# VectorE order in a blocked state-space mixer: hooks of the recursion at other steps, inverse products first in the coefficients, second score mask two operands later

## Chip, core and metric

One core of a Trainium2 chip runs the whole program, one launch. The metric is the device time in microseconds (us). Its engines are named as the profile does: PE (TensorE), DVE (VectorE), ACT (ScalarE), POOL (GpSimd), SP (the queue that issues the transfers).

## What is computed

One layer on x of 1 x 2048 x 128, in f32: a gated state-space mixer, then a small feed-forward net, each behind a layernorm and added to its input. The mixer's core, cut to what matters:

```python
bc = einsum('bti,oi->bto', value, W_bc).reshape(B, T, 32, 4, 32)
bc = bc / (sqrt(sum(bc * bc, axis=-1, keepdims=True)) + 1e-8)
Bz, Bx, Cz, Cx = (bc[..., i, :] for i in range(4))
def step(carry, inp):                  # per head (32), state (32), channel (8)
    S = 1 / (1 + dt_t * k_t + dt_t**2 * A)
    z = S * (z - dt_t * A * s + dt_t * Bz_t * u_t)
    s = s + dt_t * z + dt_t * Bx_t * u_t
    y = sum_n(Cz_t * z) + sum_n(Cx_t * s)
y = (y + skip * value) * silu(gate);  x = x + y @ W_out.T
```

## The kernel before

The 2048 steps are 8 blocks of 256 (NB = 8). Block 0 is written out, blocks 1 to 6 are a loop on every engine (Fori), block 7 is written out again; a feed-forward tail follows. A block is 8 chunks of L = 32 steps. A partition holds one of 4 heads x 32 states, and the free dimension 8 head groups x 8 chunks, in two halves of groups ("gh" 0 and 1).

Every engine has its own list of instructions, whose order is written by hand, and waits on semaphores. Per block, on DVE (block_steps, L1329):
- **coefficients** (L1118): eight "shears", dt x A x running product, into alpha (L1125, reading PSUM and pd); a Newton step on the inverse products pi, two operations (L1129, L1131); two products dt x pi (L1135). The running products come from a scan (L1115), which ACT turns into pd (L774), and ACT makes pi as exp(-ln pd) (L776, L783).
- **recursion** (L1138): M = 16 steps k, each 8 small operations of 128x128 (L1157 and L1161, both operands in SBUF). Ahead of chosen steps it calls "hooks": turn_values (L1164: value x dt, then a transpose; needs PE's dt_inner, L424), row_scales(b, 0) (L1172: an add and a reciprocal on the norms' roots; POOL's split_scales, L1003, and so all scaled operands wait for it), mask_scores(b - 1, 2) (L1229: the causal mask on the scores of the block before, half 1) and gated(b - 1) (L1236).
- **operands** (L1180), once for each half: 12 products of the raw projections with scales that PE spreads into PSUM (scale(b, k), L464; k = 0 to 3 for half 0, 4 to 7 for half 1) and with the recursion's Z and S. after_e, after_t and after_scale are places where other work is called: in half 1, mask_scores(b, 0) in after_e and mask_scores(b, 1) in after_t. turn_b (L1224) transposes the results, POOL adds and subtracts (L983 to L1001).

mask_scores(b, 0) needs PE's scores(b, 0, 0) and (b, 0, 1) and frees their PSUM bank for parts 2 and 3; mask_scores(b, 1) needs scores(b, 0, 3) (L524). PE mixes these with the projections of the next block, product(b + 1, 0, u) (L428), whose results ACT squares and copies out (rows_out, L831). ACT's inverse_products(b + 1) (L778) stands in ACT's list behind rows_out up to u = 5, and waits on the semaphore ec until DVE has read the old pi for the last time (the product "ps<-ps,pi" of half 1).

In block 0, PE computes d_rows(0, 1), value(0), d_rows(0, 0) (L695 to L699); ACT copies in the same order (L949 to L951); the scan waits for both copies of d_rows (d_out).

Of the kernel before, what the change touches and what calls it, by code (L numbers as in the profile page):

```python
# [24 lines left out]
ALU = mybir.AluOpType  # L25
# [11 lines left out]
L = 32  # L37
M = L // 2
TB = 256
NB = T // TB  # L40
CH = TB // L
# [15 lines left out]
def mixer_kernel(nc, a):  # L57
    with ExitStack() as ctx:
# [86 lines left out]
        def over_time(x):  # L145

            return x.rearrange("p (g l c) -> p g l c", l=L, c=CH)
# [226 lines left out]
        def _(pe):  # L374
# [19 lines left out]
            def d_rows(b, gh):  # L394

                if gh == 1:
                    pe.wait_ge(x4_ready, 16 * b + 16)
                    if not isinstance(b, int) or b:
                        pe.wait_ge(gate_ready, b)
                        pe.wait_ge(v_ready, 2 * b + 2)  # L400
                else:
                    pe.wait_ge(d_out, 2 * b + 1)
                for g4 in range(4):
                    g = 4 * gh + g4
                    mm = pe.matmul(ps[:, 6 + g4 // 2, TB * (g4 % 2):TB * (g4 % 2) + TB],
                                   coef[:, P * g:P * g + P], x4[:, :], start=True, stop=True)
                mm.then_inc(d_mm, 1)
# [207 lines left out]
            def second_half(b, before, after):  # L615
# [26 lines left out]
                if after:  # L642
                    product(b + 1, 0, 3)
                scores(b, 0, 3)
# [3 lines left out]
                scale(b, 7)  # L648
# [49 lines left out]
            value(0, 5)  # L698
            d_rows(0, 0)  # L699
# [58 lines left out]
        def _(act):  # L758
            def d_copy(b, gh):
                act.wait_ge(d_mm, 2 * b + 2 - gh)  # L760
                if gh == 1:
                    act.wait_ge(rec_a, REC * b)
                act.activation(d_rows_of[:, HG * gh:HG * gh + HG, 1:].rearrange("p (g c) l -> p g l c", c=CH),
                               over_time(psf[:, 3072:4096]), ACT.Copy).then_inc(d_out, 1)
# [185 lines left out]
            value(0, 5)  # L950
            d_copy(0, 0)  # L951
# [156 lines left out]
        def _(dve):  # L1108
# [9 lines left out]
            def coefficients(b):  # L1118
                dve.wait_ge(pd_turned, b + 1)
                dve.wait_ge(ec_pool, EP * b)  # L1120
                for g in range(G):
                    r = slice(CH * g, CH * g + CH)
                    if g % 4 == 0:
                        dve.wait_ge(dt_mm, 2 * b + 1 + g // 4)
                    dve.scalar_tensor_tensor(out=alpha[:, :, r], in0=over_time(slot(g // 4))[:, g % 4],  # L1125
                                             scalar=a_ch[:, g:g + 1], in1=pd[:, 0:L, r], op0=ALU.mult,
                                             op1=ALU.mult).then_inc(coef_used, 1)
                dve.wait_ge(pi_ready, b + 1)
                dve.tensor_tensor(bt[:, 1:], pd[:, 1:], pi[:, 1:], ALU.mult).then_inc(newton, 1)  # L1129
                dve.wait_ge(newton, 2 * b + 1)  # L1130
                dve.scalar_tensor_tensor(out=pi[:, 1:], in0=bt[:, 1:], scalar=2.0, in1=pi[:, 1:],  # L1131
                                         op0=ALU.subtract, op1=ALU.mult, reverse0=True).then_inc(newton, 1)
                dve.wait_ge(newton, 2 * b + 2)
                for gh in range(2):
                    dve.tensor_tensor(steps(bt, gh, 1), over_time(slot(gh)), steps(pi, gh, 1),  # L1135
                                      ALU.mult).then_inc(coef_used, 1)
# [192 lines left out]
            def block_steps(b, before, after):  # L1329
# [9 lines left out]
                hooks = {2: turn_values, 4: lambda b: row_scales(b, 0)}  # L1339
# [3 lines left out]
                coefficients(b)  # L1343
# [5 lines left out]
                operands(b, 1, after_e=lambda: after_e(1), after_t=lambda: mask_scores(b, 1))  # L1349
# [112 lines left out]
```

## Time and profile before

| what | us |
|---|---|
| median of 3 runs (range) | 1014.93 (1010.97 to 1016.95) |
| the profiled execution, its own time | 1017.04 |
| its span in the trace | 1015.2 |
| busy: DVE, PE, ACT, POOL | 822.4, 722.9, 448.7, 445.4 |
| chain that ended last, share of the span | DVE 32%, PE 27%, issue 22%, ACT 8%, POOL 6% |

Busy time says which engine is fullest; what a change is worth is read from its idle time and from who ended it. A row of the timeline gives start, duration, engine, line, operation, and in brackets the engine's idle time just before and the instruction that released it. A row with xN merges N instructions in a row. Mean granted TensorE clock of the core: 0.83.

### The profile page before, as it was taken

Reading aid. Unit: us, or ns where it says so; the run is one execution under the profiler, and the core shown is the slowest. Engines: PE = TensorE matmul, PEld = TensorE weight load, DVE = VectorE, ACT = ScalarE, POOL = GpSimd, SP = SyncE. Lnnn points to the kernel's source line nnn. Section 1 sums busy time; section 2 is a strip of 40 time slices with the busy share of each in tenths; the row PEclk is TensorE's granted clock in tenths of the full one; section 3 lists DMA queues with packets and bytes.
Section 4 is the critical chain, followed back from the end, with each engine's and each line's share of the span. In section 5 each row is a group of like instructions: output and inputs, shape, how many; then the busy total and the mean of one; then the engine's idle time right before and its main releaser. Section 6 shows DMA issues by size and latency. Waiting matters only on the chain.

```text
span 1015.2 us, 38883 instructions
## 1 busy us (share of the span) xinstructions
PE 722.9 (71%) x16816; PEld 548.3 (54%) x16816; DVE 822.4 (81%) x1630; ACT 448.7 (44%) x613; POOL 445.4 (44%) x581
## 2 busy tenths in 40 slices
PE   3249557877678768786877777875887788735488
PEld 2236345656456556565656555654665566524456
DVE  5744986899968997899789987899689979996632
ACT  2174343726273536345453636453733545430232
POOL 3000663284435643374329442654437433943700
PEclk9578877999689978789779968997978978965589
DMA  5102200220021102210112002110211011010001
GB/s 188 47 18 88 91 0 26 68 67 28 6 89 47 44 7 74 65 46 6 44 51 68 27 24 71 47 44 7 91 47 46 6 45 43 5 30 3 4 3 42
DMA packets 19112, 44.52 MB, mean 44 GB/s; under 512 B 3072, under 2 KB 9360, under 8 KB 18800
## 3 DMA queue, kind: packets, MB, share of 16 engines
q1 hardware_dynamic: 18928, 41.82, 13.2%
q8 instruction: 146, 2.39, 1.0%
q14 instruction: 38, 0.31, 0.1%
HBM read 39.13 MB, written 2.49 MB: 41 GB/s over the span
## 4 chain that ended last, share of the span: by engine, by line
DVE 32%; PE 27%; issue 22%; ACT 8%; POOL 6%; DMA 0%; DVEq 0%; ACTq 0%; POOLq 0%
DVE ZS L1161 11%; PE ps L443 10%; DVE rec_t L1157 6%; DVE ps L1186 6%; PE ps L543 5%; PE ps L459 3%; ACT pd L774 3%; POOL rt_hi L1010 2%; POOL C L1000 2%; PE ps L520 2%; DVE AB L1186 2%; DVE E L1227 2%; PE ps L744 1%; ACT AB L776 1%; PE ps L733 1%
## 5 line engine op out<-in xcount | busy, mean ns | idle before, releaser
L443 PE MATMUL ps<-V,w_ring 128*128 128x256 f32 x1024 | 286.6, 434 | 44.6 <-ACT raw L828 19.1
L443 PEld LDWEIGHTS ps<-V,w_ring 128*128 128x128 f32 x1024 | 212.6, 216 | 93.7 <-issue 38.7
L818 ACT ACTIVATE sq<-ps 128x512 f32<-128x512 f32 x128 | 75.9, 596 | 185.7 <-PE ps L443 185.3
L1161 DVE TENSOR_TENSOR ZS<-ZS,rec_t 128x128 f32<-128x128 f32 x512 | 149.9, 331 | 0.0
L1157 DVE TENSOR_TENSOR rec_t<-AB,ZS 128x128 f32<-128x128 f32 x512 | 148.4, 328 | 0.3
L543 PE MATMUL ps<-C,raw 32*32 32x32 f32 x8192 | 101.6, 208 | 50.7 <-issue 36.2
L1000 POOL TENSOR_TENSOR C<-AB,raw 128x1024 f32<-128x1024 f32 x32 | 75.5, 2385 | 132.2 <-DVE AB L1186 132.2
L543 PEld LDWEIGHTS ps<-C,raw 32*32 32x32 f32 x8192 | 92.1, 120 | 71.8 <-issue 71.8
L1037 POOL TENSOR_TENSOR st_all<-hist,kin 128x128 f32<-128x128 f32 x64 | 70.2, 1097 | 110.3 <-ACT kin L873 105.9
L459 PE MATMUL ps<-sq,band 128*32 128x256 f32 x512 | 78.5, 434 | 27.3 <-ACT sq L818 27.3
L828 ACT ACTIVATE raw<-ps 128x512 f32<-128x512 f32 x128 | 75.2, 593 | 33.5 <-PE ps L543 31.0
L479 PE MATMUL ps<-rt,sel 96*128 96x256 bf16 x256 | 45.9, 318 | 60.0 <-ACT rt L851 24.7
L1186 DVE TENSOR_TENSOR ps<-raw,ps 128x1024 f32<-128x1024 f32 x64 | 78.0, 1220 | 11.6 <-PE ps L479 11.6
L989 POOL TENSOR_TENSOR raw<-AB,E 128x1024 f32<-128x1024 f32 x16 | 38.0, 2378 | 105.4 <-DVE AB L1186 105.4
L1186 DVE TENSOR_TENSOR AB<-ps,ZS 128x1024 f32<-128x1024 f32 x64 | 75.4, 1220 | 1.1
L882 ACT ACTIVATE vb<-hist 32x512 f32<-32x512 f32 x64 | 40.2, 628 | 74.9 <-PE ps L566 52.6
L1233 DVE TENSOR_TENSOR E<-ps,causal 128x512 f32<-128x512 f32 (+1 forms) x24 | 20.7, 864 | 59.3 <-PE ps L543 59.1
L479 PEld LDWEIGHTS ps<-rt,sel 96*128 96x128 bf16 x256 | 24.6, 109 | 81.8 <-ACT rt L851 20.6
L1010 POOL TENSOR_TENSOR rt_hi<-rt,one 64x256 bf16<-64x256 f32 x16 | 29.1, 1816 | 87.8 <-DVE rt L1178 87.8
L459 PEld LDWEIGHTS ps<-sq,band 128*32 128x32 f32 x512 | 26.7, 120 | 65.9 <-ACT sq L818 32.5
L1042 POOL TENSOR_TENSOR st_all<-st_all,across 128x128 f32<-128x128 f32 x112 | 57.6, 533 | 4.4
L566 PE MATMUL ps<-C,vb 128*32 128x32 f32 x1024 | 27.6, 205 | 31.3 <-issue 31.3
(158 smaller groups left out, 1319.8 us busy)
## 6 DMA issues: line engine op xcount, KB each, us to landing
w_ring<-in_w_bc SPq DMA_DIRECT2D x64, 512.0 KB, 3.6
x_scratch<-raw SPq DMA_DIRECT2D x1, 1024.0 KB, 3.9
xt<-in_x SPq DMA_DIRECT2D x8, 128.0 KB, 2.1
out_y<-C SPq DMA_DIRECT2D x4, 256.0 KB, 2.3
x<-x_scratch SPq DMA_DIRECT2D x7, 128.0 KB, 3.4
coef<-in_sel SPq DMA_DIRECT2D x1, 512.0 KB, 5.1
w_conv<-in_conv_w SPq DMA_DIRECT2D x1, 512.0 KB, 4.4
w_ring<-in_w SPq DMA_DIRECT2D x2, 256.0 KB, 3.1
```

The costliest lines, as they stand in the source:

```text
L443: mm = pe.matmul(ps[:, 6 + u % 2, TB * i:TB * i + TB], weights[:, half, P * g4:P * g4 + P], V[:, half, :], start=(half == 0), stop=(half = ...
L459: mm = pe.matmul(ps[32 * (q % 2):32 * (q % 2) + 32, 4, 0:TB], band[:, col:col + 32], sq[:, u % 3, TB * i:TB * i + TB], start=(m == 0 and i ...
L479: mm = pe.matmul(slot(k % 2)[:, TB * g4:TB * g4 + TB], sel3[:, col:col + P], rt3[:, gh, q % 2, :], start=True, stop=True)
L543: mm = pe.matmul(ps[rows, bank, L * (k % 16):L * (k % 16) + L], EF[comp][rows, gc, :], C_rows[rows, comp, gc // CH, gc % CH, :], start=(co ...
L818: act.activation(sq[:, u % 3, :], ps[:, 6 + u % 2, :], ACT.Square).then_inc(sq_ready, 1)
L828: act.activation(raw[:, q, gh, 512 * pair:512 * pair + 512], ps[:, 6 + u % 2, :], ACT.Copy).then_inc(raw_ready, 1)
L1000: pool.tensor_tensor(by_chunk_rows(C[:, comp, gh]), over_time(part), over_time(raw[:, 3 - comp, gh]), ALU.add).then_inc(ec_pool, 1)
L1037: pool.tensor_tensor(st_t[:, :], st[c][:, :], kin[:, c], ALU.add).then_inc(st_step, 1)
L1042: pool.tensor_tensor(dst[:, :], st_t[:, :], m, ALU.mult).then_inc(st_step, 1)
L1157: dve.tensor_tensor(rec_t[:, gh], m, two_ways(ZS, *src, r), ALU.mult).then_inc(rec_m, 1)
L1161: dve.tensor_tensor(two_ways(ZS, *new, r), two_ways(ZS, *old, r), rec_t[:, gh], op).then_inc(rec_a, 1)
L1186: dve.tensor_tensor(out, x, y, ALU.mult).then_inc(ec, 1)
```

## The change

1. Hooks of the recursion: row_scales(b, 0) moves from step 4 to 2 and turn_values from 2 to 5; in block 0 they go to steps 13 and 14.
2. In all blocks but 0 the coefficients begin with the Newton step on pi, and the shears follow.
3. mask_scores(b, 1) moves from behind the T products (after_t) to behind the two products of scales 6 and 7 (after_scale); on PE, scale(b, 7) moves ahead of scores(b, 0, 3).
4. In block 0, d_rows(0, 0) goes to banks 4 and 5 and ahead of value(0), on PE and on ACT.

```diff
-            def d_rows(b, gh):
+            def d_rows(b, gh, bank=6):
...
-                else:
+                elif bank == 6:
                     pe.wait_ge(d_out, 2 * b + 1)
...
                 scores(b, 0, 2)
                 if after:
                     product(b + 1, 0, 3)
+                scale(b, 7)
                 scores(b, 0, 3)
                 if after:
                     product(b + 1, 0, 4)
                     sums(b + 1, 0, 1)
-                scale(b, 7)
...
             d_rows(0, 1)
-            value(0, 5)
-            d_rows(0, 0)
+            d_rows(0, 0, 4)
+            pe.wait_ge(d_out, 1)
+            value(0)
...
             d_copy(0, 1)
-            value(0, 5)
-            d_copy(0, 0)
+            d_copy(0, 0, 4)
+            value(0)
...
-            def coefficients(b):
+            def coefficients(b, inverse_first):
+
+                def shears():
+                    dve.wait_ge(ec_pool, EP * b)
+                    for g in range(G):
...
                 dve.wait_ge(pd_turned, b + 1)
...
+                if not inverse_first:
+                    shears()
                 dve.wait_ge(pi_ready, b + 1)
                 dve.tensor_tensor(bt[:, 1:], pd[:, 1:], pi[:, 1:], ALU.mult).then_inc(newton, 1)
...
+                if inverse_first:
+                    shears()
                 dve.wait_ge(newton, 2 * b + 2)
                 for gh in range(2):
+                    dve.wait_ge(dt_mm, 2 * b + 1 + gh)
...
-                hooks = {2: turn_values, 4: lambda b: row_scales(b, 0)}
+                hooks = {2: lambda b: row_scales(b, 0), 5: turn_values} if before else {13: lambda b: row_scales(b, 0), 14: turn_values}
...
-                coefficients(b)
+                coefficients(b, before)
...
-                operands(b, 1, after_e=lambda: after_e(1), after_t=lambda: mask_scores(b, 1))
+                operands(b, 1, after_e=lambda: after_e(1), after_scale=lambda: mask_scores(b, 1))
```

How the instructions move. On PE, in the second half of a block (here block 0): L543 are scores, L443 a product of the next block, L459 its sums, L479 a scale; the difference, with + and -:

```order
 L543 MATMUL ps<-C,raw 32x32 x64
 L443 MATMUL ps<-V,w_ring 128x256 x4
-L543 MATMUL ps<-C,raw 32x32 x64
-L443 MATMUL ps<-V,w_ring 128x256 x4
-L459 MATMUL ps<-sq,band 32x256 x4
-L479 MATMUL ps<-rt,sel 128x256 x4
+L479 MATMUL ps<-rt,sel 128x256 x4
+L543 MATMUL ps<-C,raw 32x32 x64
+L443 MATMUL ps<-V,w_ring 128x256 x4
+L459 MATMUL ps<-sq,band 32x256 x4
```

scale(b, 7) now stands ahead of scores(b, 0, 3), product(b + 1, 0, 4) and sums(b + 1, 0, 1).

On DVE, in the second half's operands, before (L1186 are the operand products, L1233 the masks):

```order
L1233 TENSOR_TENSOR E<-ps,causal 128x512
L1186 TENSOR_TENSOR ps<-raw,ps 128x1024
L1186 TENSOR_TENSOR AB<-ps,ZS 128x1024 x2
L1233 TENSOR_TENSOR E<-ps,causal 128x512
L1186 TENSOR_TENSOR ps<-raw,ps 128x1024
L1186 TENSOR_TENSOR raw<-ps,ZS 128x1024
```

and the same place in the changed kernel (L1195 are its operand products, L1242 its masks):

```order
L1242 TENSOR_TENSOR E<-ps,causal 128x512
L1195 TENSOR_TENSOR ps<-raw,ps 128x1024
L1195 TENSOR_TENSOR AB<-ps,ZS 128x1024 x2
L1195 TENSOR_TENSOR ps<-raw,ps 128x1024
L1195 TENSOR_TENSOR raw<-ps,ZS 128x1024
L1195 TENSOR_TENSOR ps<-raw,ps 128x1024
L1195 TENSOR_TENSOR raw<-ps,ZS 128x1024
L1242 TENSOR_TENSOR E<-ps,causal 128x512
L1195 TENSOR_TENSOR ps<-ps,pi 128x1024
```

The second mask now stands behind four more operand products, just ahead of the one that reads pi.

## Rows read from the trace of the kernel before

**Rows 1.** Groups by line, DVE, whole span (idle before: total, and its releasers).

```profile
L1233 DVE TENSOR_TENSOR E<-ps,causal 128x512 f32<-128x512 f32 (+1 forms) x24 | 20.7, 864 | 59.3 <-PE ps L543 59.1
...
L1167 DVE TENSOR_TENSOR E<-V,ps 128x512 f32<-128x512 f32 x8 | 8.4, 1044 | 31.1 <-PE ps L424 31.1
```

**Rows 2.** Timeline, DVE, block 0: turn_values, row_scales, recursion's end, first operand.

```profile
102.93 1.06 DVE L1167 TENSOR_TENSOR E<-V,ps 128x512 f32<-128x512 f32 x1 [16.13 <-PE ps L424]
...
108.17 1.75 DVE L1178 RECIPROCAL rt<-rt 64x256 f32<-64x256 f32 x1
...
128.77 0.48 DVE L1161 TENSOR_TENSOR ZS<-ZS,rec_t 128x128 f32<-128x128 f32 x2
...
133.77 1.23 DVE L1186 TENSOR_TENSOR ps<-raw,ps 128x1024 f32<-128x1024 f32 x1 [4.28 <-PE ps L479]
```

**Rows 3.** Timeline, POOL: first operation of split_scales, in block 0 and in block 1.

```profile
110.09 19.63 POOL L1010 TENSOR_TENSOR rt_hi<-rt,one 64x256 bf16<-64x256 f32 x1 [87.80 <-DVE rt L1178]
...
254.30 0.61 POOL L1010 TENSOR_TENSOR rt_hi<-rt,one 64x256 bf16<-64x256 f32 x1
```

**Rows 4.** Timeline, ACT, block 0: own_values' copies and the last of split_scales' copies.

```profile
115.00 2.42 ACT L861 ACTIVATE ub<-ps 32x512 f32<-32x512 f32 x4
...
131.18 0.85 ACT L851 ACTIVATE rt<-rt_mid 32x256 bf16<-32x256 bf16 x2 [0.57 <-POOL rt_mid L1014]
```

**Rows 5.** Timeline, PE, block 0's start: the second d_rows.

```profile
55.47 1.89 PE L405 MATMUL ps<-x,coef 128*128 128x256 f32 x8
```

**Rows 6.** Timeline, ACT, block 0's start: the two copies of d_rows.

```profile
51.71 2.02 ACT L763 ACTIVATE AB<-ps 128x1024 f32<-128x1024 f32 x1 [4.62 <-issue]
...
57.40 1.95 ACT L763 ACTIVATE AB<-ps 128x1024 f32<-128x1024 f32 x1 [0.89 <-PE ps L405]
```

**Rows 7.** Timeline, DVE, second half between blocks 4 and 5: second mask, product of scale 7.

```profile
611.85 0.69 DVE L1233 TENSOR_TENSOR E<-ps,causal 128x512 f32<-128x512 f32 x1 [5.66 <-PE ps L543]
...
616.12 1.23 DVE L1186 TENSOR_TENSOR ps<-raw,ps 128x1024 f32<-128x1024 f32 x1 [1.18 <-PE ps L479]
```

**Rows 8.** Timeline, ACT, same stretch: square of u = 5, table load, inverse products; and block 4's.

```profile
512.19 4.00 ACT L783 ACTIVATE pi<-AB 128x2112 f32<-128x2112 f32 x1
...
617.92 0.60 ACT L818 ACTIVATE sq<-ps 128x512 f32<-128x512 f32 x1 [2.04 <-PE ps L443]
...
619.84 1.28 ACT L783 ACT_TABLE_LOAD   x1 [0.84 <-DVE ps L1186]
621.14 4.01 ACT L783 ACTIVATE pi<-AB 128x2112 f32<-128x2112 f32 x1
```

**Rows 9.** Timeline, PE, same stretch: scale(b, 7).

```profile
615.47 0.61 PE L479 MATMUL ps<-rt,sel 96*128 96x256 bf16 x4
```

**Rows 10.** Timeline, DVE, block 4: shears, turn_values, row_scales, mask, recursion's end.

```profile
517.00 3.23 DVE L1125 SCALAR_TENSOR_TENSOR AB<-ps,a_ch,pd 128x256 f32<-128x256 f32 x8 [1.54 <-POOL C L1000]
...
533.58 1.04 DVE L1167 TENSOR_TENSOR E<-V,ps 128x512 f32<-128x512 f32 x1 [3.08 <-PE ps L424]
540.58 0.40 DVE L1176 TENSOR_SCALAR rt<-rt 64x256 f32<-64x256 f32 x1
549.21 1.20 DVE L1233 TENSOR_TENSOR E<-ps,causal 128x1024 f32<-128x1024 f32 x1
...
570.27 0.11 DVE L1347 MEMSET AB<- 128x64 f32 x1
```

**Rows 11.** Timeline, POOL, block 4: a state update behind row_scales, last of split_scales.

```profile
543.15 6.45 POOL L1037 TENSOR_TENSOR st_all<-hist,kin 128x128 f32<-128x128 f32 x1
...
560.81 1.60 POOL L1020 TENSOR_TENSOR rt<-rt,rt_mid 32x256 bf16<-32x256 f32 x2 [0.16 <-POOL rt_mid L1014]
```

**Rows 12.** Timeline, PE, block 4: end of scores(3, 1, 3), scales 0 and 1.

```profile
546.81 0.91 PE L543 MATMUL ps<-C,raw 32*32 32x32 f32 x83 [0.26 <-issue]
...
566.50 1.78 PE L479 MATMUL ps<-rt,sel 96*128 96x256 bf16 x8
```

**Rows 13.** Timeline, DVE, block 7: second mask.

```profile
934.30 0.69 DVE L1233 TENSOR_TENSOR E<-ps,causal 128x512 f32<-128x512 f32 x1 [3.21 <-PE ps L543]
```

More of the change, by code:

```diff
@@ L404, in d_rows @@
                     g = 4 * gh + g4
-                    mm = pe.matmul(ps[:, 6 + g4 // 2, TB * (g4 % 2):TB * (g4 % 2) + TB],
+                    mm = pe.matmul(ps[:, bank + g4 // 2, TB * (g4 % 2):TB * (g4 % 2) + TB],
                                    coef[:, P * g:P * g + P], x4[:, :], start=True, stop=True)
@@ L758, in _, with d_copy @@
         def _(act):
-            def d_copy(b, gh):
+            def d_copy(b, gh, bank=6):
                 act.wait_ge(d_mm, 2 * b + 2 - gh)
@@ L763, in d_copy @@
                 act.activation(d_rows_of[:, HG * gh:HG * gh + HG, 1:].rearrange("p (g c) l -> p g l c", c=CH),
-                               over_time(psf[:, 3072:4096]), ACT.Copy).then_inc(d_out, 1)
+                               over_time(psf[:, 512 * bank:512 * bank + 1024]), ACT.Copy).then_inc(d_out, 1)
             def d_copies(b):
@@ L1116, in running_products @@
                                        ).then_inc(pd_ready, 1)
-            def coefficients(b):
-                dve.wait_ge(pd_turned, b + 1)
[L1120 to L1127, printed above, removed]
+            def coefficients(b, inverse_first):
+                def shears():
+                    dve.wait_ge(ec_pool, EP * b)
+                    for g in range(G):
+                        r = slice(CH * g, CH * g + CH)
+                        if g % 4 == 0:
+                            dve.wait_ge(dt_mm, 2 * b + 1 + g // 4)
+                        dve.scalar_tensor_tensor(out=alpha[:, :, r], in0=over_time(slot(g // 4))[:, g % 4],
+                                                 scalar=a_ch[:, g:g + 1], in1=pd[:, 0:L, r], op0=ALU.mult,
+                                                 op1=ALU.mult).then_inc(coef_used, 1)
+                dve.wait_ge(pd_turned, b + 1)
+                if not inverse_first:
+                    shears()
                 dve.wait_ge(pi_ready, b + 1)
```

## Prediction, written before the changed kernel was run

> **What bounds the kernel now.** I read the idle time of DVE by line first, since DVE is the fullest engine: the two places where it waits longest for PE are the masks, 59.3 us, and turn_values, 31.1 us in six waits [rows 1]. Then the timeline of each engine in three stretches: block 0, the second half of an inner block, and the first half of an inner block. Blocks 1 to 6 repeat, so one of them is worked out, block 4.
>
> Block 0 is a wait of its own: DVE stands 16.13 us ahead of turn_values, inside its recursion, and 4.28 us ahead of the first operand [rows 2]. The second wait has a cause that must be seen with the first. Row_scales ends at 109.9, and POOL's first operation behind it, 0.61 us elsewhere, takes 19.63 us and ends when the recursion does, at 129.3 [rows 2, 3]. So a POOL operation that comes while DVE runs the recursion's small operations does not get in. In block 4 the same shows behind row_scales: a POOL operation takes 6.45 us and ends just after the mask at 549.21 begins [rows 10, 11].
>
> **Block 0 and its start.** A step of the recursion takes 1.61 us undisturbed: twelve steps between 109.9 and 129.25 [rows 2]. The two hooks now stand at steps 13 and 14, so nothing waits at step 2. From where the wait began, 86.8 (102.93 less 16.13), eleven steps bring DVE to 104.5, row_scales (2.0) to 106.5, step 13 to 108.1; PE's dt_inner is there at 102.9 [rows 2]. turn_values reads PSUM, POOL gets in there, and its split, some 3.5 us (the 19.63 us operation now as 0.61), ends by 112.
>
> What ends last then is ACT: its own_values copies end at 117.4, and two pairs of scale copies of 0.85 follow [rows 4], to 119.1; PE's scale follows. Before, DVE's first operand came 1.74 us behind ACT's last copy, which ended at 132.03 [rows 2, 4], and part of that was POOL's own last operation; I take 1.1, so the first operand starts near 120.2. That is 13.5 us earlier than 133.77. DVE's end of the recursion, near 113, no longer counts.
>
> The start gains on top. The scan waits for ACT's second copy of d_rows, which started at 57.40, behind a table load and value; the first ended at 53.73 [rows 6]. Now the second follows the first if PE has its rows: PE needs 1.89 us for them [rows 5] behind the first, so about 53.6. Gain 3.7 us; at the least 2, if PE runs them at half that speed. V comes 2 us later, under the scan and ACT's copies. Block 0 together: **17.2 us**.
>
> **Second halves (blocks 0 to 6).** DVE waits 5.66 us for the second mask and 1.18 us for scale 7 [rows 7]. Now two scale waits are left, which I put at 1.18 each; so DVE reads pi for the last time 4.5 us earlier. But the loop goes on through ACT's inverse products. Their table load waits 0.84 us for DVE [rows 8]; behind that comes ACT's own order: it cannot start before the copy of u = 5, and that hangs on PE's product 5. Scale 7's matmuls are out of PE's way there, 0.45 us of their 0.61 (the next starts before they end) [rows 9]. So the inverse products come 0.84 + 0.45 = 1.3 us earlier, and the other 3.2 us turn into a new wait of DVE: with inverse products first it waits some 4 us for ACT in each block. I take 1.2 us, as scale 7 may hold up the scores ahead of product 4 a little; seven halves give **8.4 us**. Bounds: 0, and 4.5 each.
>
> Inverse products first is itself worth 0.75 us at most: the shears started 0.8 us behind the end of ACT's inverse products, held by POOL [rows 8, 10]; now the Newton step starts right at that end. But had the shears stayed first, their 3.2 us [rows 10] would now lie inside the 4 us wait. That price is not paid at the end, since PE sets the mask, below.
>
> **First halves (blocks 1 to 7).** Call the end of ACT's inverse products zero: 516.19 in block 4 [rows 8]. Before: recursion from 11.0 (533.58 less 3.08 and two steps), mask at 33.0, recursion's end at 54.1 [rows 10]. After: from 10.3, two steps, row_scales 2.0, three steps: 20.4. POOL's state updates arrive from 17.9 on and are locked out till here. turn_values (1.75) lets POOL in, and while POOL works a step takes 2.64 us (533.58 plus 1.75 to 540.58, two steps [rows 10]); three steps: 30.0. The mask waits for PE's scores, which end at 547.72, that is 31.5 [rows 12]. So the wait moves from turn_values to the mask, and 1.4 of 3.08 us are won. POOL is no longer locked out for 6.45 us behind row_scales and ran free in the mask's wait; its split, which ended at 46.2 [rows 11], comes about 4 us earlier, so 2.5 us less of the steps behind the mask run at 2.64 instead of 1.61: 1.0 us. Together 2.4; the end would be near 51.8, and PE's scale 0 is there at 51.2 [rows 12]. PE sets the limit at 2.9, 0 is the other end. The five blocks with that wait (31.1 less 16.13 is 15.0 us [rows 1, 2]) need not all have PE this early; I take 1.8 each, **9.0 us**. Blocks 1 and 7 have no such wait and get 0.6 each from the earlier start, **1.2 us**.
>
> **Tail.** In block 7 nothing of a next block stands in PE's way; the second mask's wait of 3.21 us [rows 13] goes under the two scale products, and what follows hangs on DVE: **3.2 us**; bounds 0 and 3.2.
>
> **Sum:** 17.2 + 8.4 + 9.0 + 1.2 + 3.2 = 39.0 us. From the profiled execution's 1017.04 that is 978.0; it lies 2.1 above the median of the runs, so against the median, 1014.93, I forecast **976**. Bounds by term: 10 to 18, 0 to 31, 0 to 18, 0 to 3.2.
>
> **Rivals.**
> (a) POOL is not locked out, but waits for one DVE operation. Against: 19.63 and 6.45 us [rows 3, 11]. Then the updates start 2.5 us sooner in each first half; the five blocks gain 2.3, blocks 1 and 7 gain 1.6: 1014.9 - 43.5, about 971. Chance 0.10. The Trainium skill (SBUF — State Buffer, Who interferes with whom) says that a VectorE instruction with two SBUF inputs and a GpSimd instruction that reads SBUF exclude each other, and that the second blocks until the first finishes; by that, POOL would wait one instruction here. The trace agrees on the exclusion and not on the length: in these rows the lock passes on where DVE comes to an operation that reads PSUM.
> (b) The inner blocks give nothing: all of the masks' time becomes waiting for ACT and all of turn_values' time waiting at the mask. For it: PE and ACT, not DVE, end last at both places. 1014.9 - 17.2 - 3.2 = 994.5. Chance 0.15.
> (c) ACT is not the bound and the whole 4.5 us come out of seven second halves: 23 us more, 953. Against: ACT's list is in order. Chance 0.07.
> (d) Block 0 keeps its time, the wait only moving to the first operand: 1014.9 - 3.7 - 21.8, about 989. Against: ACT's copies are there at 119. Chance 0.08.
> (e) Slower: POOL stays locked out behind turn_values and the mask as well as behind row_scales. Its updates then run only in the 1.75 us of turn_values and in the mask's wait, about half of them; the rest comes when DVE stops at step 15 for gated, which needs the last state. From there: three updates of 1.9 us free, ACT's and PE's work on them (some 6 us), gated and a step: the end near 59 instead of 54.1, 5 us in seven blocks, 35 us against 28.8 won elsewhere: 1021. It decides once a block loses over 4.1 us. For it: the two lock-outs; against it: in this trace POOL got in behind turn_values, with steps of 2.64 us as the sign [rows 10]. Chance 0.05.
>
> **Numbers.** The forecast has 0.55, with 968 to 984 as its own range. For eight in ten the range goes from 960, between (a) and (c), to 996, past (b); (c) and (e) are left out. A measurement here tells about 0.5% from no change, 5 us: forecast, (a) to (d) are all faster; (e) and mishaps like it are slower or same. Faster 0.92, same 0.03, slower 0.05.
>
> **What would show it.** Right: no wait ahead of turn_values; POOL's first split operation in block 0 within 3 us; first operand of block 0 about 17 us earlier; the second mask without a wait, and instead about 4 us ahead of the first inverse product, released by ACT's exp, in seven blocks; a wait of 1 to 2 us at the mask of step 8; periods of the inner blocks near 106 instead of 109. Wrong: an inner block under 104 us (ACT was no bound) or over 108 (nothing won), POOL operations of 5 us and more behind turn_values or the mask, or a first operand of block 0 past 122.

## Result and profile after

The change makes the kernel faster: 964.78 us median of four runs (963.28 to 967.34) against 1014.76 (1010.97 to 1016.95), a ratio of 0.951 with a 95% interval of 0.948 to 0.955. The profiled execution took 964.25 us with a span of 962.5, so between the two profiled executions (1015.2 before) 52.7 us of span went.

Two marks in each block divide the span. R is the start of the first operand's first DVE operation; P is the end of ACT's inverse products. From R to the next P is what the prediction calls a second half, from P to R a first half; what follows the last R is the tail. Block 0 with the start is the R of block 0. All numbers are us of the profiled executions.

| stage | before | after | gain | predicted |
|---|---|---|---|---|
| start and block 0, to its first operand | 133.77 | 115.94 | 17.8 | 17.2 |
| seven second halves | 389.08 | 373.45 | 15.6 | 8.4 |
| seven first halves | 372.47 | 358.15 | 14.3 | 10.2 |
| tail | 119.88 | 114.96 | 4.9 | 3.2 |
| span | 1015.2 | 962.5 | 52.7 | 39.0 |

**Block 0.** DVE's timeline of the changed kernel, answering to [rows 2]:

```profile
100.74 0.31 DVE L1185 TENSOR_SCALAR rt<-rt 64x256 f32<-64x256 f32 x1
101.09 1.75 DVE L1187 RECIPROCAL rt<-rt 64x256 f32<-64x256 f32 x1
...
104.31 1.05 DVE L1176 TENSOR_TENSOR E<-V,ps 128x512 f32<-128x512 f32 x1
...
115.94 1.23 DVE L1195 TENSOR_TENSOR ps<-raw,ps 128x1024 f32<-128x1024 f32 x1 [5.28 <-PE ps L479]
```

POOL's and ACT's timelines in the same stretch, answering to [rows 3] and [rows 4]:

```profile
103.01 1.84 POOL L1011 TENSOR_TENSOR rt_hi<-rt,one 64x256 bf16<-64x256 f32 x1 [80.26 <-DVE rt L1187]
```

```profile
111.06 2.42 ACT L862 ACTIVATE ub<-ps 32x512 f32<-32x512 f32 x4
113.50 0.85 ACT L852 ACTIVATE rt<-rt_hi 32x256 bf16<-32x256 bf16 x2
114.38 0.85 ACT L852 ACTIVATE rt<-rt_mid 32x256 bf16<-32x256 bf16 x2
```

Turn_values no longer waits (16.13 us before), POOL's first split operation takes 1.84 us instead of 19.63, and ACT's copies are what the first operand waits for: they end at 115.23, the operand starts 0.7 us later.

**Waits of DVE.** Its groups by line over the whole span, answering to [rows 1], with the first inverse product between them:

```profile
L1242 DVE TENSOR_TENSOR E<-ps,causal 128x512 f32<-128x512 f32 (+1 forms) x24 | 20.7, 861 | 18.5 <-PE ps L543 18.4
...
L1135 DVE TENSOR_TENSOR AB<-pd,pi 128x2048 f32<-128x2048 f32 x8 | 18.3, 2292 | 36.0 <-ACT pi L784 36.0
...
L1176 DVE TENSOR_TENSOR E<-V,ps 128x512 f32<-128x512 f32 x8 | 8.4, 1045 | 0.0
```

The masks' wait falls from 59.3 to 18.5 us and that of turn_values from 31.1 to nothing. In their place 36.0 us stand ahead of the first inverse product, released by ACT: 5.12 in block 0, where the order is the old one (5.13 before), and 4.1 to 4.5 in each of the other seven, where there was none.

**One inner block.** DVE's timeline of block 4 and of its second half, answering to [rows 7, 10], and the second mask of block 7, answering to [rows 13]:

```profile
483.55 2.29 DVE L1135 TENSOR_TENSOR AB<-pd,pi 128x2048 f32<-128x2048 f32 x1 [4.46 <-ACT pi L784]
...
503.71 1.04 DVE L1176 TENSOR_TENSOR E<-V,ps 128x512 f32<-128x512 f32 x1
...
514.02 1.23 DVE L1242 TENSOR_TENSOR E<-ps,causal 128x1024 f32<-128x1024 f32 x1 [0.47 <-PE ps L543]
...
534.64 1.23 DVE L1195 TENSOR_TENSOR ps<-raw,ps 128x1024 f32<-128x1024 f32 x1
...
572.03 1.23 DVE L1195 TENSOR_TENSOR ps<-raw,ps 128x1024 f32<-128x1024 f32 x1 [1.17 <-PE ps L479]
...
575.61 1.23 DVE L1195 TENSOR_TENSOR ps<-raw,ps 128x1024 f32<-128x1024 f32 x1 [1.09 <-PE ps L479]
...
578.01 0.68 DVE L1242 TENSOR_TENSOR E<-ps,causal 128x512 f32<-128x512 f32 x1
...
888.30 0.68 DVE L1242 TENSOR_TENSOR E<-ps,causal 128x512 f32<-128x512 f32 x1
```

ACT's timeline behind block 4's second mask, answering to [rows 8]:

```profile
582.52 0.60 ACT L819 ACTIVATE sq<-ps 128x512 f32<-128x512 f32 x1 [1.69 <-PE ps L443]
583.02 0.59 ACT L829 ACTIVATE raw<-ps 128x512 f32<-128x512 f32 x1
583.62 1.28 ACT L784 ACT_TABLE_LOAD   x1
584.92 3.86 ACT L784 ACTIVATE pi<-AB 128x2112 f32<-128x2112 f32 x1
```

The second masks start without a wait, two waits of 1.1 us at the scale operands are left, and ACT's table load comes straight behind the copy of u = 5, no longer behind DVE. The new wait of 4.46 us follows in the next block, as it does in this one. The first operand starts at 534.64 without a wait: the recursion's end, not PE's scale 0, is the bound there now.

**What the prediction had not seen: the clock of TensorE.** The stretches table of PE in two second halves of the same execution (columns: stretch, length, PE busy with its instructions, granted clock, DMA share, GB/s). The first three are blocks 3's R and what follows, the last three block 4's, at the same distances from R:

```profile
432.00:448.00 16.00, 12.59 (x56) 0.89 0.03 8
448.00:458.00 10.00, 6.59 (x177) 0.83 0.01 3
458.00:466.00 8.00, 6.53 (x273) 0.79 0.06 7
534.70:550.70 16.00, 12.29 (x62) 1.00 0.03 8
550.70:560.70 10.00, 5.70 (x169) 0.64 0.02 3
560.70:568.70 8.00, 5.99 (x261) 0.50 0.02 4
```

PE's timeline, its product 2 in these two halves:

```profile
462.98 1.99 PE L443 MATMUL ps<-V,w_ring 128*128 128x256 f32 x8
...
566.53 3.78 PE L443 MATMUL ps<-V,w_ring 128*128 128x256 f32 x8
```

A granted clock of 1.00 is 2.4 GHz and 0.50 is 1.2 GHz. In block 4 the clock is full for 16 us, then falls to half and stays there through product 2, which takes 3.78 us; in block 3 it drops for a while in the first stretch, is up again sooner, and the same eight matmuls take 1.99 us. ACT's unit 2, the table load and P come behind product 2. The drop in the first stretch does not decide it: in the same three stretches block 2 has 0.87, 0.84 and 0.50 and its product 2 takes 3.78 us, block 6 has 1.00, 0.86 and 0.74 and its product 2 takes 1.99. In blocks 3, 5 and 6 product 2 takes 1.99 us, and these second halves last 51.5, 52.1 and 52.4 us; blocks 1, 2 and 4 last 53.6, 53.8 and 54.1. Before, it took over 3 us in all seven, and blocks 1 to 6 lasted 54.9 to 55.6.

### The profile page after: what moved, and what is told of

It reads as the page before. It is cut to its first block, busy times and chain, and to the rows that moved or that the text cites. A ratio compares the mean times of both kernels' runs of the same rounds, so it can differ in the third digit from the quotient of the medians.

```text
span 962.5 us, 38905 instructions
## 1 busy us (share of the span) xinstructions
PE 704.2 (73%) x16816; PEld 537.5 (56%) x16816; DVE 824.1 (86%) x1630; ACT 448.2 (47%) x613; POOL 408.8 (42%) x581
## 4 chain that ended last, share of the span: by engine, by line
PE 33%; DVE 25%; issue 20%; ACT 12%; POOL 4%; ACTq 0%; DVEq 0%; POOLq 0%; DMA 0%
PE ps L443 14%; DVE ZS L1170 8%; PE ps L543 7%; DVE rec_t L1166 5%; DVE ps L1195 4%; PE ps L459 4%; ACT pd L775 3%; ACT pi L784 2%; DVE AB L1195 2%; POOL C L1001 2%; PE ps L745 1%; PE ps L520 1%; DVE E L1236 1%; ACT AB L777 1%; PE ps L734 1%
## 5 line engine op out<-in xcount | busy, mean ns | idle before, releaser
L443 PE MATMUL ps<-V,w_ring 128*128 128x256 f32 x1024 | 280.2, 427 | 41.5 <-ACT raw L829 16.5
L443 PEld LDWEIGHTS ps<-V,w_ring 128*128 128x128 f32 x1024 | 208.5, 212 | 92.7 <-issue 41.6
L1166 DVE TENSOR_TENSOR rec_t<-AB,ZS 128x128 f32<-128x128 f32 x512 | 152.4, 339 | 0.3
L543 PE MATMUL ps<-C,raw 32*32 32x32 f32 x8192 | 99.1, 206 | 49.7 <-issue 34.5
L543 PEld LDWEIGHTS ps<-C,raw 32*32 32x32 f32 x8192 | 89.7, 118 | 68.0 <-issue 67.6
L1038 POOL TENSOR_TENSOR st_all<-hist,kin 128x128 f32<-128x128 f32 x64 | 59.2, 925 | 130.2 <-ACT kin L874 125.8
L1195 DVE TENSOR_TENSOR ps<-raw,ps 128x1024 f32<-128x1024 f32 x64 | 78.1, 1220 | 14.4 <-PE ps L479 14.4
L459 PE MATMUL ps<-sq,band 128*32 128x256 f32 x512 | 72.8, 408 | 19.6 <-ACT sq L819 19.6
L1195 DVE TENSOR_TENSOR AB<-ps,ZS 128x1024 f32<-128x1024 f32 x64 | 75.4, 1220 | 1.1
L479 PE MATMUL ps<-rt,sel 96*128 96x256 bf16 x256 | 42.3, 299 | 45.1 <-DVE AB L1195 16.4
L479 PEld LDWEIGHTS ps<-rt,sel 96*128 96x128 bf16 x256 | 24.0, 104 | 62.5 <-issue 21.1
L459 PEld LDWEIGHTS ps<-sq,band 128*32 128x32 f32 x512 | 25.4, 114 | 54.4 <-ACT sq L819 24.7
L1043 POOL TENSOR_TENSOR st_all<-st_all,across 128x128 f32<-128x128 f32 x112 | 51.2, 477 | 4.4
L764 ACT ACTIVATE AB<-ps 128x1024 f32<-128x1024 f32 x16 | 32.0, 2013 | 37.1 <-PE ps L405 32.7
L1135 DVE TENSOR_TENSOR AB<-pd,pi 128x2048 f32<-128x2048 f32 x8 | 18.3, 2292 | 36.0 <-ACT pi L784 36.0
L405 PE MATMUL ps<-x,coef 128*128 128x256 f32 x128 | 36.2, 434 | 16.4 <-ACT AB L764 11.8
```

Source lines behind the costliest of these rows:

```text
L443: mm = pe.matmul(ps[:, 6 + u % 2, TB * i:TB * i + TB], weights[:, half, P * g4:P * g4 + P], V[:, half, :], start=(half == 0), stop=(half = ...
L459: mm = pe.matmul(ps[32 * (q % 2):32 * (q % 2) + 32, 4, 0:TB], band[:, col:col + 32], sq[:, u % 3, TB * i:TB * i + TB], start=(m == 0 and i ...
L479: mm = pe.matmul(slot(k % 2)[:, TB * g4:TB * g4 + TB], sel3[:, col:col + P], rt3[:, gh, q % 2, :], start=True, stop=True)
L543: mm = pe.matmul(ps[rows, bank, L * (k % 16):L * (k % 16) + L], EF[comp][rows, gc, :], C_rows[rows, comp, gc // CH, gc % CH, :], start=(co ...
L1038: pool.tensor_tensor(st_t[:, :], st[c][:, :], kin[:, c], ALU.add).then_inc(st_step, 1)
L1043: pool.tensor_tensor(dst[:, :], st_t[:, :], m, ALU.mult).then_inc(st_step, 1)
```

## Experiments

Each was timed beside the kernel before on the same chip (e11 once). The table gives the median with its ratio and interval, and the stages of the profiled execution. The last column counts the inner blocks whose product 2 took 1.99 us.

| run | median us | ratio to before (95%) | R of block 0 | second halves | first halves | tail | product 2 at 1.99 |
|---|---|---|---|---|---|---|---|
| before | 1014.8 | 1 | 133.8 | 389.1 | 372.5 | 119.9 | 0 |
| changed | 964.8 | 0.951 (0.948 to 0.955) | 115.9 | 373.5 | 358.2 | 115.0 | 3 |
| e1 block 0's hooks back | 981.4 | 0.966 (0.963 to 0.968) | 129.4 | 378.3 | 358.5 | 115.5 | 1 |
| e2 second mask and scale 7 back | 981.6 | 0.967 (0.964 to 0.969) | 115.8 | 384.2 | 362.2 | 118.6 | 3 |
| e3 inner hooks back | 976.1 | 0.961 (0.959 to 0.963) | 115.6 | 377.0 | 368.9 | 115.8 | 0 |
| e4 coefficients first | 957.3 | 0.943 (0.941 to 0.946) | 117.2 | 368.6 | 355.8 | 115.3 | 4 |
| e5 and third mask at 10 | 965.7 | 0.952 (0.948 to 0.955) | 116.2 | 380.1 | 359.2 | 116.2 | 1 |
| e6 and ACT's order | 963.3 | 0.953 (0.948 to 0.958) | 112.9 | 370.3 | 353.9 | 116.3 | 4 |
| e8 start back | 965.7 | 0.953 (0.951 to 0.956) | 119.8 | 372.6 | 356.0 | 115.5 | 3 |
| e9 scale 7 alone back | 983.2 | 0.973 (0.969 to 0.977) | 116.7 | 382.8 | 362.2 | 117.7 | 4 |
| e10 e4 and ACT's order | 958.9 | 0.948 (0.944 to 0.953) | 113.2 | 371.5 | 353.8 | 115.6 | 5 |
| e11 block 0's row_scales at 9 | 967.4, one run | | 116.1 | 372.6 | 361.7 | 115.2 | 3 |
| e12 inner hooks alone | 1001.8 | 0.990 (0.986 to 0.993) | 131.6 | 383.7 | 365.3 | 119.4 | 3 |
| e13 second mask alone | 996.2 | 0.985 (0.982 to 0.989) | 133.0 | 377.4 | 367.2 | 115.3 | 0 |

### e1: block 0's hooks back

```
-  ... if before else {13: lambda b: row_scales(b, 0), 14: turn_values}
+  ... if before else {2: turn_values, 4: lambda b: row_scales(b, 0)}
```

> The changed kernel with block 0's two hooks back at steps 2 (turn_values) and 4 (row_scales). Theory: block 0's gain of 17.8 us up to its first operand (133.77 to 115.94) is 3.7 us of the start and 14.1 us of the hooks, so POOL's first split operation takes near 19 us again, DVE waits near 16 us ahead of turn_values, the first operand comes at about 130, and the time is 964.8 + 14.1 = about 979. Rival: POOL's long operation is only a symptom and PE's products with ACT's copies bound block 0 anyway; then the time stays within 3 us of 965.

981.4 us, 16.6 more; the rival falls. DVE's and POOL's timelines show both old rows again, and the first operand starts at 129.37, 13.4 us later:

```profile
98.53 1.06 DVE L1176 TENSOR_TENSOR E<-V,ps 128x512 f32<-128x512 f32 x1 [15.76 <-PE ps L424]
...
124.97 0.11 DVE L1356 MEMSET AB<- 128x64 f32 x1
129.37 1.23 DVE L1195 TENSOR_TENSOR ps<-raw,ps 128x1024 f32<-128x1024 f32 x1 [4.28 <-PE ps L479]
```

```profile
105.69 19.63 POOL L1011 TENSOR_TENSOR rt_hi<-rt,one 64x256 bf16<-64x256 f32 x1 [83.25 <-DVE rt L1187]
```

In this profile the second halves are longer by 4.9 us as well, though their code is the same; product 2 took 1.99 us in one of them instead of three. So between 13.4 and 16.6 us are block 0's. e1 puts back two things at once, the wait of 15.76 us inside the recursion and POOL's long operation, so no run shows how they share the 13.4. An estimate from the rows: DVE is through with the recursion at 125.1 and waits 4.28 us more for what hangs on POOL's split, so at most 4.3 us are POOL's, and the other 9 the wait's.

### e11: block 0's row_scales at step 9

```
-  ... else {13: lambda b: row_scales(b, 0), 14: turn_values}
+  ... else {9: lambda b: row_scales(b, 0), 14: turn_values}
```

> The changed kernel with block 0's row_scales at step 9 instead of 13; turn_values stays at step 14. Theory: POOL's first split operation is kept out as long as DVE runs the recursion's small operations, and gets in when DVE comes to turn_values, which reads PSUM: it starts near 96.5 and ends a little behind 104.3, so it takes 8 to 9 us (1.84 with row_scales at 13, 19.63 in the kernel before, where no such operation came until the recursion's end). Rival: POOL waits for one DVE instruction of 0.5 us at a time; then it takes 1 to 3 us and the split is done by 101. In both cases ACT's own_values copies end at the same time and the first operand of block 0 stays within 1 us of 116.

POOL's and DVE's timelines:

```profile
96.50 8.31 POOL L1011 TENSOR_TENSOR rt_hi<-rt,one 64x256 bf16<-64x256 f32 x1 [73.93 <-DVE rt L1187]
104.89 0.67 POOL L1013 TENSOR_TENSOR rt<-rt,rt_hi 64x256 f32<-64x256 f32 x1
```

```profile
104.27 1.04 DVE L1176 TENSOR_TENSOR E<-V,ps 128x512 f32<-128x512 f32 x1
```

The theory holds, and the rival's 1 to 3 us fall: the operation lasts 8.31 us and ends 0.5 us behind the start of turn_values. So the same operation took 1.84, 8.31 and 19.63 us, by how long it was until DVE left the recursion's small operations. The Trainium skill (SBUF — State Buffer, Who interferes with whom) says that a VectorE instruction with two SBUF inputs contends with a GpSimd instruction that reads SBUF, and that one with at most one SBUF input, outside the two-port modes, does not. The trace agrees with both: the recursion's operations have two and keep POOL out, and turn_values, whose other input is PSUM, lets it in. What the runs add is the length: not one DVE instruction of 0.5 us, but the whole train of them. That holds for a POOL operation that arrives while the train is running. Once POOL is in, the two alternate: behind block 4's turn_values in the changed kernel POOL's operations take 0.3 to 0.6 us each, and two of the recursion's take up to 0.95 us instead of 0.48. What decides between keeping out and alternating, the runs do not settle. The first operand came at 116.14, unmoved, since ACT's copies set it.

### e2 and e9: second mask and scale 7

e2 undoes both moves, e9 that of PE's scale 7 alone:

```
-                scale(b, 7)
                 scores(b, 0, 3)
                 ...
                     sums(b + 1, 0, 1)
+                scale(b, 7)
 (e2 only)
-                operands(b, 1, ..., after_scale=lambda: mask_scores(b, 1))
+                operands(b, 1, ..., after_t=lambda: mask_scores(b, 1))
```

> The changed kernel with the second mask back ahead of the scale-6 operand and PE's scale 7 back behind the scores and product 4. Theory: these two moves alone gave the second halves' 15.65 us and the tail's 4.9 us, so the time is near 985, the mask waits 5 to 6 us again and PE's product 2 takes 3.78 us in all of the inner blocks. Rival one: the three blocks in which PE's product 2 took 1.99 instead of 3.78 us (5.4 us together, and what follows it) don't come from these moves; then product 2 keeps 1.99 in some blocks and the time is 975 to 980. Rival two: DVE's 4.4 us wait for ACT hides what DVE loses here, so only the tail is lost: about 970.

> The changed kernel with PE's scale 7 back behind the scores and product 4; the second mask stays behind the operand of scale 7. Theory: the two moves work only together: DVE needs scale 7 ahead of the mask, PE gives it behind product 4, so DVE waits there 5 to 7 us in place of the mask and the time is that of the run with both moved back, 978 to 984. Rival: the mask was the wait that counted and scale 7 alone is worth 0.45 us in a block: 966 to 969.

e2 took 981.6 us, 16.8 more, between the theory's 985 and rival one's 975 to 980, and rival one's sign is there: product 2 kept 1.99 us in three blocks, so these moves don't bring it. Its second halves with that product last 53.2 to 53.6 us, the others of the inner blocks 55.1 to 56.5; against 52.0 and 53.9 on the mean in the changed kernel the moves are worth 1.4 to 1.9 us at equal clock. The rest of the undone gain stands in the first halves (4.0) and the tail (3.7).

e9 took 983.2, as much as e2: the mask's move wins nothing without scale 7's, and the rival falls. Scale 7's move without the mask's was not run. DVE's timeline, block 4's operand of scale 7:

```profile
590.18 1.23 DVE L1195 TENSOR_TENSOR ps<-raw,ps 128x1024 f32<-128x1024 f32 x1 [6.70 <-PE ps L479]
```

The mask has no wait of its own any more, but all of it stands ahead of the operand in front.

### e13: second mask and scale 7 alone

The kernel before with the two moves of e2 made and nothing else.

> The kernel before with the second mask behind the operand of scale 7 and PE's scale 7 ahead of the last scores, nothing else. Theory: with PE's product 2 at 3.78 us in all blocks the second halves shorten by 1.9 us each (55.3 before, 53.4 in the run with these moves but the old hooks, all at 3.78), the tail by 3.6 to 4.9: 13.3 + 4 = 17, about 997, and no block shows product 2 at 1.99 us. Rival one, the prediction's size: 1.2 us in each half and 3.2 in the tail, 1003. Rival two: turn_values' wait for PE at step 2 takes back what the second halves give: 1008 to 1012.

996.2 us, 15.9 less than before in the same comparison; the theory's 17 is nearest. Product 2 took over 3 us in all blocks, and the second halves of blocks 1 to 6 last 53.1 to 54.0 instead of 54.9 to 55.6: 1.8 us each at the same clock. The tail gave 4.6. Rival two is seen, though its size is not: turn_values at step 2 waits longer for PE, as in block 4 (3.08 before), on DVE's timeline:

```profile
522.19 1.04 DVE L1167 TENSOR_TENSOR E<-V,ps 128x512 f32<-128x512 f32 x1 [5.24 <-PE ps L424]
```

and the first halves still got 5.3 us shorter in all.

### e3 and e12: the inner hooks

e3 takes the changed kernel and puts blocks 1 to 7 back; e12 takes the kernel before and gives those blocks the new steps:

```
e3
-  hooks = {2: lambda b: row_scales(b, 0), 5: turn_values} if before else ...
+  hooks = {2: turn_values, 4: lambda b: row_scales(b, 0)} if before else ...
e12
-  hooks = {2: turn_values, 4: lambda b: row_scales(b, 0)}
+  hooks = {2: lambda b: row_scales(b, 0), 5: turn_values} if before else {2: turn_values, 4: lambda b: row_scales(b, 0)}
```

> The changed kernel with turn_values back at step 2 and row_scales back at step 4 in blocks 1 to 7, block 0 as changed. Theory: the first halves gained 14.3 us in seven blocks (0.73 + 12.63 + 0.94) by these hooks; turn_values waits about 3 us for PE in the inner blocks again, POOL has an operation of about 6 us behind row_scales, and the time is 974 to 979. Rival: the first halves got shorter because PE's scores for the mask come about 1.2 us earlier after the end of ACT's inverse products; then the hooks are worth little and the time is within 4 us of 965.

> The kernel before with the inner hooks of the change alone: row_scales at step 2, turn_values at step 5 in blocks 1 to 7. Theory: what was lost when these hooks alone were undone, 11.3 us, is won here: 1003; and since it is the hooks that let PE run product 2 at 1.99 us in some blocks (none with the hooks undone, none before, one to four in the other runs), one or more blocks show that. Rival: undone alone, the parts lose 38 of the 50 us, so some of them work only together; with the second mask where it was, DVE is late at the recursion's start and PE's scores are not the bound, so the hooks alone give 16 us or more: 998 or less.

e3 took 976.1, as the theory had it; turn_values waits 2.3 to 4.3 us in five blocks. The first halves grew by 10.8 us. The second halves, whose code e3 does not touch, grew by 3.6, and no block had product 2 at 1.99 us.

e12 took 1001.8, 10.3 less, by the theory again: the first halves gave 7.2 and the second halves 5.4, with the second mask where it was. Its product 2 in two neighbouring halves on PE's timeline:

```profile
377.69 1.99 PE L443 MATMUL ps<-V,w_ring 128*128 128x256 f32 x8
```

```profile
485.32 3.78 PE L443 MATMUL ps<-V,w_ring 128*128 128x256 f32 x8
```

Over all profiles: where turn_values stands at step 2 of the inner blocks (before, e3, e13) none of 18 inner blocks has product 2 at 1.99 us; where it stands at step 5 (eleven profiles) 34 of 66 have. So the hooks in the first half decide something in the second half. Why the clock is up in one block and not in its neighbour with the same code, none of the runs settles.

### e8: the start back

```
-            d_rows(0, 0, 4)
-            pe.wait_ge(d_out, 1)
-            value(0)
+            value(0, 5)
+            d_rows(0, 0)
```

and the same on ACT.

> The changed kernel with the start as before: the second group of rows of block 0 after value, into the same two banks as the first. Theory: block 0's scan starts 3.7 us later again (59.45 against 55.71) and all of block 0 with it: 964.8 + 3.7 = 968.5. Rival: the start takes PE's value earlier, PE's products and ACT's copies bound block 0's first operand, so the time stays within 1.5 us of 965.

965.7 us, and the ratios' intervals (0.951 to 0.956 and 0.948 to 0.955) overlap: no difference can be told. The rival's reason is wrong all the same. Block 0's first operand comes at 119.78, 3.8 us later, so products and copies did not hide the start. But the last block's first operand is only 0.9 us later (848.4 against 847.5): the first halves are 2.1 us shorter in all than in the changed kernel's profile (1.9 of it in block 6), the second halves 0.9. Between blocks with the same code the spread is as large as the term.

### e4: the coefficients first

```
-                coefficients(b, before)
+                coefficients(b, False)
```

> The changed kernel with the inverse products behind the eight coefficients again, in all blocks. In the changed kernel DVE waits 4.4 us for ACT ahead of the first inverse product in seven blocks, while the coefficients' 3.2 us would fit into that wait. Theory (the prediction's): the recursion starts about 3.2 us earlier in seven blocks, but the mask at step 8 waits for PE's scores, whose time does not move: its waits of 0.2 to 0.9 us become 3.4 to 4.1, and the time stays at 965, give or take 3. Rival one: DVE bounds the first half (it reaches the first operand without a wait in blocks 1 to 6), so 3.2 us are won in each of seven blocks: 942 to 946. Rival two: inverse products first is itself part of the gain, through the POOL operations that the coefficients wait for: 0.75 us in seven blocks, 970.

957.3 us: between the theory and rival one, and faster than the changed kernel (the intervals of the ratios don't meet). DVE's timeline of block 5:

```profile
586.35 3.23 DVE L1127 SCALAR_TENSOR_TENSOR AB<-ps,a_ch,pd 128x256 f32<-128x256 f32 x8 [3.17 <-PE ps L416]
...
618.11 1.22 DVE L1242 TENSOR_TENSOR E<-ps,causal 128x1024 f32<-128x1024 f32 x1 [1.73 <-PE ps L543]
...
638.06 1.23 DVE L1195 TENSOR_TENSOR ps<-raw,ps 128x1024 f32<-128x1024 f32 x1
```

The theory and rival one were wrong on a number that they shared. The coefficients do not fit into the 4.4 us: they wait 3.17 us themselves for PE's dt rows and end 2.0 us behind P (587.6). So the recursion starts 1.2 us earlier than in the changed kernel, counted from P, not 3.2. The mask starts 30.5 us behind P, as there (514.02 less 483.44 is 30.6), and its wait is 1.3 us longer: that part of the theory holds. Behind the mask the way to R takes 19.95 us instead of 20.62. In the profiles the first halves gave 2.3 us in all; the second halves gave 4.8, of which 2.3 in block 0's, where both kernels run the same code, so it is spread. One block more has product 2 at 1.99 us. The five runs (954.9 to 960.7) lie below all four of the changed kernel, so the gain is there, but it is not traced to a place: in e8's profile the first halves, with the changed kernel's code, are 2.1 us shorter as well.

### e5, e6, e10: attempts at more

e5 adds to e4 the third mask at step 10; e6 adds to e5, and e10 to e4, ACT's scale copies ahead of own_values:

```
e5
-                    hooks[8] = lambda b: mask_scores(b - 1, 2)
+                    hooks[10] = lambda b: mask_scores(b - 1, 2)
e6, e10
-                own_values(b)
                 split_scales(b, 0)
+                own_values(b)
```

> The changed kernel with the coefficients first and the third mask moved from step 8 to step 10. With the coefficients first alone the time was 957.3 and the mask at step 8 waited 1.2 to 1.7 us in three inner blocks, 3.4 and 5.0 us in two. Theory: that wait is what kept the 3.2 us of each block from being won; at step 10 it is gone, DVE reaches the first operand that much earlier and then waits for PE's scale 0, which in that run started 1.5 us ahead of the first operand (636.59 against 638.1): 0.8 to 1.1 us won in six blocks, 951 to 953. Rival: PE needs the masked scores for its local outputs, so the later mask only moves the wait to gated at step 15: 957 or a little more.

> As the run before, and ACT makes its scale copies (1.71 us) ahead of its own_values copies (2.43 us) in every block, so PE's scale 0, which waits for the scale copies, can come 2.4 us earlier. Theory: at the first operand ACT's own_values copies are now the bound, so 1.5 to 2.4 us are won over the run before in each of eight blocks: 934 to 941. Rival one: PE's scale 1 needs own_values and the wait only moves there, behind four DVE operations of 1.2 us, so nothing is seen of it; but POOL's split is not there in time, ACT waits for it and everything behind comes later: 953 to 960. Rival two: DVE bounds the first half alone, so ACT's order does not matter: the time of the run before, within 2 us.

> The changed kernel with the coefficients first in all blocks (957.3 alone, ratio 0.9433) and ACT's scale copies ahead of its own_values copies; the third mask stays at step 8. Theory: in inner blocks DVE reaches the first operand without a wait, so ACT's order matters only in block 0, where DVE waits 5.6 us there and 2.4 to 3.3 us of it go (with the same order and the third mask at step 10, block 0's first operand came at 112.9 instead of 116.2), and its time is near 954. Rival one: PE's scale 0 and gate start 2.4 us earlier in each block and the second halves gain too: 945 or less. Rival two: what PE's granted clock does in the inner blocks outweighs it, and the runs spread over 955 to 970 as those with the third mask at step 10 did.

e5 took 965.7, 8 more than e4: the theory falls. The masks' wait fell from 22.3 us in e4 to 11.1, but gated, at step 15, waits 11.2 us for PE instead of 2.7. That is the rival's mechanism; the price is higher than the rival's, and only one block had product 2 at 1.99 us. The profiled execution took 973.5 us, 8 above the median, so its rows show which wait grew rather than what it costs. DVE's groups by line in e5:

```profile
L1242 DVE TENSOR_TENSOR E<-ps,causal 128x512 f32<-128x512 f32 (+1 forms) x24 | 20.6, 859 | 11.1 <-PE ps L543 10.8
...
L1251 DVE TENSOR_TENSOR YG<-SV,ps 128x512 f32<-128x512 f32 x8 | 5.5, 686 | 11.2 <-PE ps L566 11.2
```

e6's median of 963.3 stands on runs from 955 to 969: the theory's 934 to 941 falls, and its two rivals, 953 to 960 and within 2 us of e5's 965.7, can't be told apart by time. In e10, 958.9 on runs from 953 to 967, block 0's first operand came at 113.17 with a wait of 1.42 us (117.18 and 5.58 in e4): 4 us won there, where the theory had 2.4 to 3.3, while the total is not better than e4's, as rival two had it. In e6 the two shorter runs, 955.1 and 958.2 us, had mean granted clocks of 0.862 and 0.864, the two longer ones, 968.4 and 969.2, had 0.849 and 0.842; in e10 the clocks don't order the times in this way (952.9 us at 0.865, 966.7 at 0.864), so what spreads them is open. Of all versions e4 is the fastest that a measurement can tell from the change.

## Why the prediction was right, and where it was not

The profiled gain is 52.7 us against 39.0 forecast, and the four stages were short by 0.6, 7.2, 4.1 and 1.7 us. The time of 964.8 lies outside the forecast's own range of 968 to 984 and inside the wide one, 960 to 996. Rival (a), 971, is nearer by number, but its mechanism is refuted (below).

**Block 0, 17.2 forecast, 17.8 measured.** Both things named are there, DVE's wait inside the recursion and POOL's split locked out by it. e1 shows that together they are worth 13.4 us at the first operand; e11 shows the lock-out, and that 8.31 us of it cost nothing once the wait is gone. So the wait is the greater part by the estimate above, and a price for the lock-out alone is not shown. ACT's copies end last, and the first operand was forecast at 116.6 (133.77 less 17.2), measured at 115.94. The start's 3.7 us are there at that operand (3.8 in e8) but can't be seen in the end time.

**Second halves, 1.2 us each forecast, 2.2 measured.** The signs named for this term were there: no wait at the second mask, 1.1 us at the two scale operands, 4.4 us at the first inverse product, ACT's table load without its wait. The mechanism is right and the size was off, for two reasons. At equal clock a half gave 1.4 us in the changed kernel (55.3 less 53.9, blocks with product 2 above 3 us) and 1.8 in e13, against 1.2. And three blocks with product 2 at 1.99 us gave 1.9 us more each, 5.6 together. That the sum left out: it took PE's product 2 as it stood in the trace of before, where no block had it at full clock. The periods from R to R of blocks 1 to 6 were 104.7, 105.3, 102.7, 105.3 and 105.4 us, where near 106 was forecast. One lies under the 104 that was named as a sign that ACT is no bound, yet the wait for ACT stands there too (4.46 us): it is the period with block 3's product 2 at 1.99 us. The new wait of 4.4 us also shows why rival (c), the whole 4.5 us in each half, did not come: ACT's list holds.

**First halves of blocks 2 to 6, 1.8 us each forecast, 2.5 measured.** The wait moved to the mask as forecast, but shorter: 0.2 to 0.9 us in four of these blocks instead of the 1.5 worked out, and 4.33 in block 6. Worked out was a mask at P + 31.5 and R at P + 51.8; in block 4 it is 30.6 and 51.2. R at 51.2 is where the prediction put PE's scale 0, but DVE does not wait for PE there; it arrives at that time by itself. POOL's first state update of block 4 is kept out for 4.06 us, until turn_values, on its timeline (6.45 in [rows 11]):

```profile
500.06 4.06 POOL L1038 TENSOR_TENSOR st_all<-hist,kin 128x128 f32<-128x128 f32 x1 [18.27 <-ACT kin L874]
```

The mis-sized term is the 1.8. It counted the hooks alone, while the second mask's moves also shorten the first halves: 4.0 us in e2, 5.3 in e13. Blocks 1 and 7 were forecast at 1.2 together and gave 1.7.

**Inverse products first, forecast free at the end.** This step failed. The prediction said that the coefficients' 3.2 us would otherwise lie inside the 4 us wait and that the price is not paid since PE sets the mask. By e4 only 1.2 us would lie in it, as PE's dt rows are late, and yet the price is paid: 957.3 against 964.8.

**Tail, 3.2 forecast with 3.2 as its upper bound, 4.9 measured.** The second mask's moves carry it (3.7 in e2, 4.6 in e13). The bound was wrong: it took the mask's wait as all there was to win. Where the other 1.7 us come from was not traced.

**Rivals.** (a), POOL waiting for one operation at a time, is refuted by e11's 8.31 us, and by the 2.3 to 4.8 us for which one of POOL's state updates is still kept out in each of blocks 1 to 7, until turn_values. (b) and (d) would have shown as no gain in the inner blocks or in block 0; (e) needs POOL locked out behind turn_values and the mask, where its operations now take 0.3 to 0.8 us. Undone or made one at a time the parts give 16.6 (e1), 0.9 (e8), 10.3 (e12) and 15.9 us (e13), and inverse products first costs 7.5 (e4): 36.2 of the 50.0. The missing 13.8 are more than the 10 us or so that, by an estimate, these runs' intervals leave open, so the parts seem to win something jointly. No run shows where, and inverse products first was not run alone on the kernel before.

## What to carry to other kernels

A wait that moves to another engine's list is worth what that list lets through, not what DVE waited: here 1.4 to 1.9 us of 5.7. Before counting something as free because it fits into a wait, ask when its own inputs arrive: the coefficients' 3.2 us found 1.2. And durations of PE read from the trace of before belong to the clock of before; where a change alters what PE waits for, the same matmuls can come out at the other level, and that alone was a tenth of this gain.

## What the runs showed of the hardware

The same eight matmuls took 3.78 us at a granted clock of 0.50 and 1.99 us at 1.00, in neighbouring blocks of one execution with the same code. In the halves where they were fast the clock was up again sooner (0.74 to 0.79 in the last of the three stretches in blocks 3, 5 and 6, against 0.50 in blocks 2 and 4). An early drop came with both outcomes, so it does not decide; the cause stays open. Whether a block falls on the one side or the other makes some 2 us.

A POOL operation with SBUF inputs that arrives while a train of DVE's two-input SBUF operations runs waits the train out, 19.63 us at the longest here, and enters when the train ends or DVE comes to an operation that reads PSUM (8.31 and 1.84 us); behind that, POOL and the train alternate. To place one such DVE operation behind what POOL waits for, and to take away DVE's wait inside the recursion, was worth 13.4 us at block 0's first operand, the two together.
